# Convolution taps moved from TensorE to VectorE and GpSimd, relu to ScalarE, in a state-space, attention and feed-forward kernel

## Chip, cores and metric

The kernel runs on one core of a Trainium2 chip. The metric is the device time of one execution in microseconds (us), the median of several runs. The core's engines are TensorE (PE in the profile; PEld is its weight load), VectorE (DVE), ScalarE (ACT), GpSimd (POOL) and SyncE (SP), which issues the transfers. Each takes its instructions strictly in its own order and meets the others at semaphores.

## What is computed

The input is `x` of 8 images, 64 x 64 pixels, 96 channels. Layer 0 normalises in groups, projects to 192 inner channels and a gate `z`, runs a depthwise 3 x 3 convolution, a selective scan in four directions, a norm, the gate and an output projection. Layer 1 is a linear attention and a feed-forward network (96 to 384 to 96) with values rounded to 8-bit and 16-bit floats. Cut to what the change touches:

```python
xc = lax.conv_general_dilated(xc, conv_w, (1, 1), 'SAME',
        dimension_numbers=('NCHW', 'OIHW', 'NCHW'), feature_group_count=D_INNER)
xa = jax.nn.silu(xc + conv_b[None, :, None, None])
...
def _qlinear(x, W, b):
    y = q_acc(jnp.einsum('bsk,nk->bsn', q_mul(x), q_mul(W)))
    return q_acc(y + q_mul(b))
h = jax.nn.relu(_qlinear(x, W1, b1))
y = _qlinear(h, W2, b2)
```

## The kernel before

Each image goes through two stages. The scan stage (about 1290 us) walks 16 tiles of 24 scans: VectorE scans, GpSimd multiplies, ScalarE takes exponentials, TensorE sums. The tail (about 250 us) holds the norm and gate, the output projection, four half layer norms (`layer_norm(n)`), attention and the feed-forward network. Into it the convolution of the next image is woven. The convolution of image 0 stands in a prologue of its own, and the tail of image 7 has no convolution in it.

The convolution works in 16 groups a image. Group r = 2c + t is a chunk c of 8 rows x 64 pixels (512 columns) of channel half t. For each group:

- TensorE (`conv`) multiplies by the input projection alone into bank 7 (tap 4's weights, L523). ScalarE copies this to `in_out[:, r % 8]` in SBUF (`copy_in`, L819), the projected input without a tap weight.
- TensorE makes four whole taps 0, 2, 6, 8 (L528) in fp32, with the projection folded into the weights, into bank 4 + r % 3, and two 64-column edge rows (L531, L533), which the chunked `in_out` can't give. A fp32 matmul is two instructions in the trace, so eight L528 instructions are four taps.
- VectorE (`conv_taps`, L1127) adds taps 4, 3, 5, 1, 7 into that bank, one multiply-and-add each, with `in_out` shifted by a pixel or a row. Each waits for the one before.
- ScalarE (`take_conv`, L825) applies silu and frees the bank. The next image's first projections wait for all 16 groups (L545).

The orders are written by hand. On VectorE, group 0 of the next image stands in the wait of `layer_norm(1)` for its squares, group 1 behind the wait for the Gram matrix (L1296 to L1298), group 2 ahead of the attention additions, group 3 in `layer_norm(3)`, groups 4 to 6 before the feed-forward loop, and one group in each of its eight turns (two, 14 and 15, in the last). On ScalarE `copy_in` and `take_conv` are placed to match, among copies that other engines wait for.

A turn c of the feed-forward loop: TensorE `up(c + 1)` (L760, three matmuls into banks 0 to 2), group 7 + c of `conv`, then the down matmuls (L775), which wait for the fp8 copies of turn c and for ScalarE's L1033 of the turn before. ScalarE rounds three tiles to 16 bits (`round_h`, L1019), runs `copy_in` and `take_conv`, and then takes the down result (L1033). VectorE runs relu(c + 1) (L1336, bias and max on 16-bit data), a group of taps, the bias (L1350) and the residual (L1354). GpSimd casts to fp8 (L1427).

## Time and profile before

| | us |
|---|---|
| median of 3 runs | 12411.17 (12405.62 to 12420.23) |
| the profiled execution | 12403.48 |
| its span, first to last instruction | 12401.7 |
| VectorE busy | 11360.7 (92%) |
| TensorE busy | 10175.0 (82%) |
| GpSimd busy | 9685.0 (78%) |
| ScalarE busy | 5529.7 (45%) |
| mean granted TensorE clock | 0.921 of 2.4 GHz |

Busy shares over the span say little of the tail, which is a sixth of the time and has other limits than the scan stage. The readings below are therefore by stretches and by the order of instructions in time. A row of the view by time merges consecutive instructions of a line; the difference of two starts is the pace, which is a little shorter than the busy time of a single one since their ends overlap. The profile was taken of one execution, 7.7 us under the median.

### The profile page before, as it was taken

The page shows a single profiled execution, that of the slowest core. Times are in us where ns is not written, and L with a number is a line of the kernel's source. Part 1 is how long each engine was busy: PE and PEld are TensorE (multiplying, and loading weights), DVE is VectorE, ACT ScalarE, POOL GpSimd, SP SyncE. Part 2 cuts the span into 40 slices and gives each one's busy share as a digit, 9 for nine tenths or more (in the row PEclk, how much of TensorE's full clock was granted, in tenths as well). Part 3 has the DMA queues.
Part 4 walks back from the last instruction along what each step waited for, and adds up shares of the span by engine and source line. Part 5 has one row for each costly group of instructions (what it writes and reads, how often), then busy time and mean ns, then how long its engine had stood idle before and what let it go on. Part 6 is the DMA issues. An engine that isn't in the chain of part 4 may idle for free.

```text
span 12401.7 us, 104817 instructions
## 1 busy us (share of the span) xinstructions
PE 10175.0 (82%) x25904; PEld 3697.1 (30%) x25904; DVE 11360.7 (92%) x7742; ACT 5529.7 (45%) x7011; POOL 9685.0 (78%) x4292
## 2 busy tenths in 40 slices
PE   6888878888788888888878888888887888878887
PEld 2222232222322233222332223322233222322223
DVE  7999889998899988999789997899978999799997
ACT  3444444444444444444444444444444444444443
POOL 4999649996599955999559995699946999479994
PEclk8999989999899998999989999899998999989998
DMA  3666436664366643666446663466634666346663
GB/s 108 197 199 198 143 107 197 197 199 137 112 198 200 198 128 121 198 199 199 121 129 197 197 198 116 136 198 198 198 108 143 198 198 198 99 153 198 199 198 89
DMA packets 587171, 2078.45 MB, mean 168 GB/s; under 512 B 86861, under 2 KB 87405, under 8 KB 583335
## 3 DMA queue, kind: packets, MB, share of 16 engines
q1 hardware_dynamic: 586502, 2071.12, 55.6%
q8 instruction: 227, 3.72, 0.1%
q14 instruction: 442, 3.61, 0.1%
HBM read 2041.42 MB, written 29.36 MB: 167 GB/s over the span
## 4 chain that ended last, share of the span: by engine, by line
POOL 54%; issue 21%; PE 13%; DVE 9%; ACT 2%; POOLq 0%; DMA 0%; DVEq 0%; SPq 0%; ACTq 0%
POOL work L1394 38%; POOL work L1404 11%; DVE work L1194 4%; POOL both L1378 4%; PE ps L528 3%; PE ps L602 1%; PE ps L673 1%; DVE ps L1127 1%; PE ps L737 1%; DVE ps L1176 1%; PE ps L523 1%; PE ps L656 1%; PE ps L662 1%; PE ps L657 1%; PE ps L663 1%
## 5 line engine op out<-in xcount | busy, mean ns | idle before, releaser
L1394 POOL TENSOR_TENSOR work<-work 128x1024 f32<-128x1024 f32 x3072 | 7166.4, 2356 | 712.4 <-DVE work L1194 709.4
L600 PE MATMUL ps<-work,ident 128*128 128x512 f32 x8192 | 4023.6, 626 | 0.0
L1194 DVE TENSOR_TENSOR_SCAN work<-work,carry,ps 128x1024 f32<-128x1024 f32 x1728 | 3953.7, 2328 | 0.0
L587 PE MATMUL ps<-stack,sel_b 96*128 96x512 bf16 x4608 | 1495.1, 409 | 1883.6 <-DVE work L1194 1852.3
L883 ACT ACTIVATE work<-both,a_neg 128x1024 f32<-128x1024 f32 x2304 | 2576.8, 1142 | 1033.8 <-DVE work L1194 1003.4
L1176 DVE TENSOR_TENSOR ps<-both,ps 128x1024 f32<-128x1024 f32 x2304 | 2713.3, 1214 | 166.9 <-PE ps L587 152.9
L878 ACT ACTIVATE ps<-both,a_neg 128x1024 f32<-128x1024 f32 x768 | 858.8, 1118 | 3947.8 <-DVE work L1194 3947.2
L600 PEld LDWEIGHTS ps<-work,ident 128*128 128x128 f32 x8192 | 1654.8, 202 | 1637.7 <-issue 1406.5
L602 PE MATMUL ps<-work,fold 128*64 128x512 f32 x4096 | 2008.0, 631 | 0.0
L1404 POOL TENSOR_TENSOR work<-both,work 128x1024 f32<-128x1024 f32 x768 | 1805.8, 2351 | 10.2 <-issue 9.2
L587 PEld LDWEIGHTS ps<-stack,sel_b 96*128 96x128 bf16 x4608 | 284.0, 99 | 3696.0 <-DVE work L1194 3444.0
L1194 DVE TENSOR_TENSOR_SCAN work<-ps,carry,work 128x1024 f32<-128x1024 f32 x576 | 1340.8, 2328 | 29.5 <-POOL work L1404 13.1
L1427 POOL CAST work<-work 128x512 fp8e5<-128x512 f16 x192 | 116.6, 645 | 1562.3 <-DVE work L1336 1557.9
L1194 DVE TENSOR_TENSOR_SCAN work<-work,ps 128x1024 f32<-128x1024 f32 x576 | 1282.9, 2268 | 0.0
L602 PEld LDWEIGHTS ps<-work,fold 128*64 128x64 f32 x4096 | 535.4, 143 | 1197.8 <-issue 1123.9
L1378 POOL TENSOR_TENSOR both<-both,xa 128x1024 f32<-128x1024 f32 x128 | 334.2, 2611 | 398.3 <-DVE both L1157 398.3
L1127 DVE SCALAR_TENSOR_TENSOR ps<-work,taps,ps 128x504 f32<-128x504 f32 (+2 forms) x640 | 462.7, 725 | 124.1 <-PE ps L707 55.6
L528 PE MATMUL ps<-padded,wconv 96*128 96x512 f32 x1024 | 496.2, 630 | 0.6 <-ACT xb L825 0.6
L1194 DVE TENSOR_TENSOR_SCAN work<-ps,work 128x1024 f32<-128x1024 f32 x192 | 435.8, 2270 | 20.7 <-POOL work L1404 15.3
L611 PE MATMUL ps<-y,ident 128*128 128x512 f32 (+1 forms) x768 | 441.5, 658 | 0.0
L1157 DVE SCALAR_TENSOR_TENSOR both<-dt,ps 128x1024 f32<-128x1024 f32 x256 | 306.1, 1196 | 66.0 <-ACT dt L857 66.0
L1378 POOL TENSOR_TENSOR both<-both,xb 128x1024 f32<-128x1024 f32 x128 | 334.0, 2609 | 24.0 <-DVE both L1157 24.0
(158 smaller groups left out, 7242.7 us busy)
## 6 DMA issues: line engine op xcount, KB each, us to landing
work<-bc SPq DMA_DIRECT2D x2560, 512.0 KB, 4.2
work<-bc SPq DMA_DIRECT2D x2560, 256.0 KB, 4.8
bc<-proj SPq DMA_DIRECT2D x128, 128.0 KB, 3.5
both<-in_x SPq DMA_DIRECT2D x8, 1536.0 KB, 9.5
work<-in_x SPq DMA_DIRECT2D x8, 1536.0 KB, 6.3
out<-y SPq DMA_DIRECT2D x8, 1536.0 KB, 5.1
y<-in_conv_w SPq DMA_DIRECT2D x1, 864.0 KB
sel_b<-in_sel_b SPq DMA_DIRECT2D x1, 576.0 KB
```

Of the source, the lines that this page charges most:

```text
L528: mm = pe.matmul(bank(acc), wconv[:, tap, cols], xn[:, c * RT + dy:c * RT + dy + RT, dx:dx + WW], start=(tap == PE_TAPS[0]), stop=False)
L587: m = pe.matmul(bank(2 * x_pair(u) + q), sel_b[:, u, :], stack[0:96, tile.s % 2, q * T:(q + 1) * T], start=True, stop=True)
L600: m = pe.matmul(bank(YB + q), ident[:, :], p, start=(u == 0), stop=(u == U0 - 1))
L602: m = pe.matmul(ps[0:DH, YB + q, :], fold[:, :], p, start=(u == U0), stop=(u == U - 1))
L878: act.activation(pair(2 * x_pair(u)), src, ACT.Exp, scale=scale).then_inc(dp_ready, 1)
L883: act.activation(da[:, v_index(u) % DR, :], src, ACT.Exp, scale=scale).then_inc(da_ready, 1)
L1127: dve.scalar_tensor_tensor(out=dst, in0=src, scalar=taps[:, t, tap:tap + 1], in1=dst, op0=ALU.mult, op1=ALU.add).then_inc(conv_tap, 1)
L1176: dve.tensor_tensor(x_, du[:, half_of(u), :], x_, ALU.mult).then_inc(mult_done, 1)
L1194: dve.tensor_tensor_scan(scan_order(h[:, u % HR, :], tile.k), scan_order(decay, tile.k), scan_order(new, tile.k), 0.0 if tile.first else c ...
L1378: pool.tensor_tensor(shaped(du[:, half, :], k), shaped(delta[:, half, :], k), tile_of(xb if half else xa, slice(0, P), k, tile.pos), ALU.m ...
L1394: pool.tensor_tensor(c_, h[:, u % HR, :], c_, ALU.mult).then_inc(p_done, 1)
L1404: pool.tensor_tensor(x_, du[:, half_of(u), :], x_, ALU.mult).then_inc(xp_ready, 1)
```

## The change

Whole taps 0 and 2 leave TensorE. VectorE takes them (in one multiply-and-add each), and TensorE gets a 64-column row for each at the top edge of the chunk, so that three rows at the top and one at the bottom remain. Taps 4 and 3 leave VectorE. GpSimd multiplies the group by each tap's weight (two `tensor_scalar` into `dt` and `du[:, 1]`, idle in the tail) and adds them; VectorE adds the sum to the bank at the end of its group. So VectorE has six instructions a group where it had five. The relu and its bias go from VectorE to ScalarE, behind each set of three roundings in `round_h`. GpSimd's order in the tail is groups 0 to 6, then the casts one turn ahead of the taps. The number of set-up instructions is the same.

```diff
-PE_TAPS, EDGE_TAPS, DVE_TAPS = [0, 2, 6, 8], [1, 7], [4, 3, 5, 1, 7]
+PE_TAPS, TOP_TAPS, LAST_TAP = [6, 8], [0, 1, 2], 7
+DVE_TAPS, POOL_TAPS = [5, 1, 7, 0, 2], (4, 3)
+DVE_OPS, POOL_OPS = len(DVE_TAPS) + 1, len(POOL_TAPS) + 1
...
-                    pe.matmul(ps[:, acc, 0:WW], wconv[:, 1, cols], xn[:, c * RT, 1:1 + WW],
-                              start=False, stop=False)
-                    pe.matmul(ps[:, acc, T - WW:T], wconv[:, 7, cols], xn[:, (c + 1) * RT + 1, 1:1 + WW],
+                    for tap in TOP_TAPS:
+                        pe.matmul(ps[:, acc, 0:WW], wconv[:, tap, cols], xn[:, c * RT, tap:tap + WW],
+                                  start=False, stop=False)
+                    pe.matmul(ps[:, acc, T - WW:T], wconv[:, LAST_TAP, cols], xn[:, (c + 1) * RT + 1, 1:1 + WW],
                               start=False, stop=True).then_inc(conv_ready, 1)
...
                         act.copy(h16[:, r % 6, :], bank(r % 3)).then_inc(h_rounded, 1)
+                    for m_ in range(HM):
+                        r = HM * c + m_
+                        act.wait_ge(h_rounded, b * PER["h_rounded"] + r + 1)
+                        if r >= 6:
+                            act.wait_ge(h8_ready, b * PER["h8_ready"] + r - 5)
+                        act.activation(h16b[:, r % 6, :], h16[:, r % 6, :], ACT.Relu, bias=b1[:, m_:m_ + 1])\
+                            .then_inc(h_relu, 1)
...
                         dve.scalar_tensor_tensor(out=dst, in0=src, scalar=taps[:, t, tap:tap + 1], in1=dst,
                                                  op0=ALU.mult, op1=ALU.add).then_inc(conv_tap, 1)
+                    dve.wait_ge(conv_tap, m * PER["conv_tap"] + DVE_OPS * r + len(DVE_TAPS))
+                    dve.wait_ge(pool_tap, m * PER["pool_tap"] + POOL_OPS * (r + 1))
+                    acc = bank(4 + r % 3)
+                    dve.tensor_tensor(acc, acc, tap_sum(r), ALU.add).then_inc(conv_tap, 1)
...
-                        dve.tensor_scalar(h16b[:, r % 6, :], h16[:, r % 6, :], b1[:, m_:m_ + 1], 0.0,
-                                          ALU.add, ALU.max).then_inc(h_relu, 1)
...
+            def conv_taps(m, groups):
+
+                for r in groups:
+                    t = r % 2
+                    if r >= 2:
+                        pool.wait_ge(conv_tap, m * PER["conv_tap"] + DVE_OPS * (r - 1))
+                    pool.wait_ge(in_copied, m * PER["in_copied"] + r + 1)
+                    pool.sem_inc(passed, 1)
+                    middle, left = POOL_TAPS
+                    pool.tensor_scalar(tap_sum(r), in_out[:, r % 8, :], taps[:, t, middle:middle + 1], None,
+                                       ALU.mult).then_inc(pool_tap, 1)
+                    pool.tensor_scalar(tap_part(r), in_out[:, r % 8, :], taps[:, t, left:left + 1], None,
+                                       ALU.mult).then_inc(pool_tap, 1)
+                    pool.wait_ge(pool_tap, m * PER["pool_tap"] + POOL_OPS * r + 2)
+                    dst, src = shifted(tap_sum(r), tap_part(r), left)
+                    pool.tensor_tensor(dst, dst, src, ALU.add).then_inc(pool_tap, 1)
...
+                if more:
+                    conv_taps(b + 1, range(0, 7))
+                to_fp8(0)
+                for c in range(NT):
+                    if c + 1 < NT:
+                        to_fp8(c + 1)
+                    if more:
+                        conv_taps(b + 1, range(7 + 9 * c // 8, 7 + 9 * (c + 1) // 8))
```

## Rows read from the trace of the kernel before

**Rows 1.** Stretches: length, busy time (count) of each engine, granted clock, DMA share, GB/s
```profile
150.00:1440.00 1290.00, 1054.58 (x2451) 357.35 (x2451) 1246.92 (x730) 586.11 (x683) 1182.99 (x507) 0.92 0.66 196
1440.00:1710.00 270.00, 229.78 (x805) 107.03 (x803) 175.10 (x239) 113.02 (x202) 31.90 (x32) 0.87 0.13 44
...
1644.00:1650.00 6.00, 6.00 (x31) 3.28 (x30) 5.83 (x11) 3.28 (x8) 1.78 (x3) 1.00 0.00 1
```

**Rows 2.** VectorE by time, norms and attention of image 0: start, length, instruction
```profile
1548.71 1.76 DVE L1284 TENSOR_TENSOR work<-work 128x1536 f32<-128x1536 f32 x1 [0.69 <-ACT work L961]
...
1554.46 3.77 DVE L1127 SCALAR_TENSOR_TENSOR ps<-work,taps,ps 128x512 f32<-128x512 f32 x5 [0.20 <-DVE work L1278]
...
1584.98 0.55 DVE L1260 TENSOR_TENSOR work<-work,ps 128x384 f32<-128x384 f32 x1 [0.92 <-PE ps L737]
...
1604.27 3.77 DVE L1127 SCALAR_TENSOR_TENSOR ps<-work,taps,ps 128x512 f32<-128x512 f32 x5 [0.20 <-DVE work L1278]
...
1614.29 11.12 DVE L1127 SCALAR_TENSOR_TENSOR ps<-work,taps,ps 128x512 f32<-128x512 f32 x15
```

**Rows 3.** VectorE by time, the feed-forward loop of image 0
```profile
1631.04 3.77 DVE L1127 SCALAR_TENSOR_TENSOR ps<-work,taps,ps 128x512 f32<-128x512 f32 x5 [2.60 <-PE ps L533]
...
1636.97 3.76 DVE L1127 SCALAR_TENSOR_TENSOR ps<-work,taps,ps 128x512 f32<-128x512 f32 x5
1640.64 0.55 DVE L1350 TENSOR_TENSOR y<-y,b 128x384 f16<-128x384 f16 x1
...
1641.70 1.27 DVE L1336 TENSOR_SCALAR work<-work,b 128x512 f16<-128x512 f16 x3
1642.89 3.76 DVE L1127 SCALAR_TENSOR_TENSOR ps<-work,taps,ps 128x512 f32<-128x512 f32 x5
...
1671.37 3.77 DVE L1127 SCALAR_TENSOR_TENSOR ps<-work,taps,ps 128x512 f32<-128x512 f32 x5
1676.11 3.77 DVE L1127 SCALAR_TENSOR_TENSOR ps<-work,taps,ps 128x512 f32<-128x512 f32 x5 [0.97 <-PE ps L533]
```

**Rows 4.** TensorE by time, one turn of that loop
```profile
1638.63 3.59 PE L528 MATMUL ps<-padded,wconv 96*128 96x512 f32 x8
1642.06 0.33 PE L531 MATMUL ps<-padded,wconv 96*128 96x64 f32 x2
1642.23 0.39 PE L533 MATMUL ps<-padded,wconv 96*128 96x64 f32 x2
```

**Rows 5.** Groups by line and shape: count, busy us, mean ns of one
```profile
L1229 DVE TENSOR_TENSOR y<-y,ps 128x512 f32<-128x512 f32 x64 | 44.0, 688 | 165.3 <-PE ps L657 165.3
```

**Rows 6.** ScalarE by time: a copy in the norms, the loop's entry
```profile
1548.52 0.57 ACT L819 COPY work<-ps 128x512 f32<-128x512 f32 x1
...
1621.77 0.69 ACT L825 ACTIVATE xb<-ps,conv_b 128x512 f32<-128x512 f32 x1 [1.07 <-DVE ps L1127]
1622.35 3.02 ACT L1019 CAST work<-ps 128x512 f16<-128x512 f32 x6
```

**Rows 7.** Single lines of GpSimd: durations in ns, min/median/max
```profile
L1427 POOL CAST work<-work x192: 608/614/936, 1625.8 to 12391.5; 128x512 fp8e5<-128x512 f16 x192
L1394 POOL TENSOR_TENSOR work<-work x3072: 2329/2355/2403, 176.4 to 12216.3; 128x1024 f32<-128x1024 f32 x192
```

**Rows 8.** Last image's feed-forward loop by time: GpSimd, and VectorE beside it
```profile
12375.41 2.11 POOL L1427 CAST work<-work 128x512 fp8e5<-128x512 f16 x3 [1.60 <-DVE work L1336]
...
12376.09 0.95 DVE L1350 TENSOR_TENSOR y<-y,b 128x384 f16<-128x384 f16 x1
...
12377.85 1.25 DVE L1336 TENSOR_SCALAR work<-work,b 128x512 f16<-128x512 f16 x3
12379.02 0.95 DVE L1350 TENSOR_TENSOR y<-y,b 128x384 f16<-128x384 f16 x1
```

**Rows 9.** VectorE by time, last group of the prologue's convolution
```profile
141.75 3.77 DVE L1127 SCALAR_TENSOR_TENSOR ps<-work,taps,ps 128x512 f32<-128x512 f32 x5 [0.97 <-PE ps L533]
```

**Rows 10.** Groups by line: ScalarE's table loads for silu, one image's share two
```profile
L825 ACT ACT_TABLE_LOAD x15 | 19.2, 1283 | 0.3
```

More of the change, by code:

```diff
@@ L267, in bass_vmamba_attn_ffn @@
         conv_tap = sem("conv_tap")
+        pool_tap = sem("pool_tap")
         conv_act = sem("conv_act")
@@ L369, in by_row, with shifted, tap_sum, tap_part @@
             return ap if k % 2 == 0 else ap.rearrange("p w h -> p h w")
+        def shifted(dst, src, tap):
+            dy, dx = tap // 3 - 1, tap % 3 - 1
+            dst, src = (a.rearrange("p (h w) -> p h w", w=WW) for a in (dst, src))
+            return (dst[:, max(0, -dy):RT - max(0, dy), max(0, -dx):WW - max(0, dx)],
+                    src[:, max(0, dy):RT - max(0, -dy), max(0, dx):WW - max(0, -dx)])
+        def tap_sum(r):
+            return dt[:, r % 2 * T:(r % 2 + 1) * T]
+        def tap_part(r):
+            return du[:, 1, r % 2 * T:(r % 2 + 1) * T]
         def scan_order(ap, k):
@@ L1058, in _ @@
             step(dve.tensor_copy(wconv[:, 4, :], w_in))
-            for tap in PE_TAPS + EDGE_TAPS:
+            for tap in PE_TAPS + TOP_TAPS + [LAST_TAP]:
                 step(dve.tensor_tensor(wconv[:, tap, :], w_in, cw[:, tap, :], ALU.mult))
@@ L1119, in conv_taps @@
                     for e, tap in enumerate(DVE_TAPS):
[L1120 to L1124 removed]
+                        dst, src = shifted(bank(4 + r % 3), in_out[:, r % 8, :], tap)
                         if e:
[L1126 removed]
+                            dve.wait_ge(conv_tap, m * PER["conv_tap"] + DVE_OPS * r + e)
                         dve.scalar_tensor_tensor(out=dst, in0=src, scalar=taps[:, t, tap:tap + 1], in1=dst,
                                                  op0=ALU.mult, op1=ALU.add).then_inc(conv_tap, 1)
+                    dve.wait_ge(conv_tap, m * PER["conv_tap"] + DVE_OPS * r + len(DVE_TAPS))
+                    dve.wait_ge(pool_tap, m * PER["pool_tap"] + POOL_OPS * (r + 1))
+                    acc = bank(4 + r % 3)
+                    dve.tensor_tensor(acc, acc, tap_sum(r), ALU.add).then_inc(conv_tap, 1)
             channel_stats(0)
@@ L1327, in image @@
                 to_e5m2(1)
-                def relu(c):
-                    for m_ in range(HM):
-                        r = HM * c + m_
-                        dve.wait_ge(h_rounded, b * PER["h_rounded"] + r + 1)
-                        if r >= 6:
-                            dve.wait_ge(h8_ready, b * PER["h8_ready"] + r - 5)
-                        dve.tensor_scalar(h16b[:, r % 6, :], h16[:, r % 6, :], b1[:, m_:m_ + 1], 0.0,
-                                          ALU.add, ALU.max).then_inc(h_relu, 1)
                 if more:
                     conv_taps(b + 1, range(4, 7))
-                relu(0)
                 for c in range(NT):
-                    if c + 1 < NT:
-                        relu(c + 1)
                     if more:
@@ L1417, in image, with to_fp8 @@
                             new_state(t, u)
-                for c in range(NT):
+                def to_fp8(c):
                     for m_ in range(HM):
```

13 lines of the change are left out of this document (4 added, 9 removed).

## The prediction, made before the changed kernel had run

> **What bounds the kernel now.** I read the busy times by stretch first, then each engine's instructions in order of time through one tail, then single lines for the prices. The scan stage takes 1290 of every 1538 us or so, and nothing of the change runs in it; its scans and products stay as they are [rows 1]. All that can move is the tail of seven images, the prologue, and the tail of the last image. In the tail as a whole no engine is full, TensorE being busy 230 of 270 us and VectorE 175 [rows 1]. So I went by time. In the norms VectorE works its instructions one behind the other, with groups 0, 1 and 3 of the next image's taps among them (group 1's row is like the two shown): the chain runs through these groups [rows 2]. Groups 4 to 6 follow without a gap. In the feed-forward loop a turn takes 5.92 us (1636.97 to 1642.89), and VectorE has no idle time in it, as 3.67 + 1.06 + 1.19 = 5.92 for taps, bias with residual, and relu [rows 3]. TensorE is also full there: 6.00 of 6.00 us busy at the full clock, against 3.28 for ScalarE and 1.78 for GpSimd [rows 1]. Two engines are balanced, so relieving one alone gives nothing. The reader should see that TensorE's relief is large and VectorE's is the difference of two numbers.
>
> **TensorE.** Eight L528 instructions pace at 3.43 us, so two whole taps less save 1.72 us a group; two more 64-column rows at 0.17 each cost 0.34 [rows 4]. The turn of 5.92 becomes 4.54 on TensorE, and it stops being the bound if its clock stays. In the norms its convolution work already lies beside VectorE's, so the relief there is worth nothing.
>
> **VectorE's taps.** Before, the five cover 512, 504, 504, 448, 448 columns and pace at 3.67. After, they cover 504, 448, 448, 441, 441, about 0.05 less for the first, and the addition of GpSimd's sum follows. The trace has no addition of SBUF to PSUM of just this kind; L1229 (one input in SBUF, one in PSUM, 512 columns) takes 0.688 [rows 5], and a tap has a mean pace of 0.73 (3.67 / 5). At a pace some 0.07 under its busy time, as the others have, the addition costs 0.62, and it could be 0.7 if the additional waits cost something. The group grows by 0.6 us (0.55 to 0.7), to 4.28.
>
> **Relu.** VectorE loses 1.19 us a turn [rows 3]. ScalarE gets three activations with a bias pointer. Its silu with such a pointer takes 0.69 [rows 6]; the plain casts pace at 0.49 (six in 3.02). I take 0.60 a relu as pace, 1.8 for three, between 1.5 and 2.1. ScalarE's turn then has 3.28 + 1.8 = 5.1 us, under VectorE's. But in ScalarE's order the relus stand ahead of `copy_in`, for which TensorE's next group, VectorE's taps and GpSimd's all wait. Within a steady turn this is covered: from the end of a group of taps ScalarE does its silu (0.7), L1033 (0.5, what is left of 3.28), three casts (1.5), three relus (1.8) and the copy (0.6), 5.1 us together, and that copy is wanted only by the group after the next, a turn and 1.06 us later.
>
> **GpSimd.** No multiplication by a scalar stands in the trace. From below, a one-input cast of 512 columns takes 0.61; from above, a two-input product of 1024 takes 2.355, half of it 1.18 [rows 7]. I take 0.61 for each multiplication, since they have one input, and 1.18 for the sum: 2.6 us a group with two hops, 3.7 at the upper end. With the casts (1.78) a turn has 4.4 us, or 5.5. In a group VectorE wants the sum only 3.7 us after it began, and GpSimd may begin when the input is copied, at the same time or before. I price the wait at zero; at 3.7 it would begin to show.
>
> **What GpSimd's work does to VectorE's.** This is the term I weigh most. In images 0 to 6 bias and residual take 1.06 together (1640.64 to 1641.70) while GpSimd is idle [rows 3]. In the last image the same pair takes 1.76 (12376.09 to 12377.85) beside GpSimd's casts, and L1350 itself 0.95 in place of 0.55 [rows 8]. Both read two operands from SBUF. The taps and the new addition read only one from there, and I charge nothing to them. The GPSIMD Engine Reference of the Trainium skill (the table at its head) states that GpSimd shares its SBUF interfaces with VectorE, with contention for VectorE instructions that have two SBUF inputs; by that rule, the rows of the last image agree. After the change GpSimd's taps of a group start once its input is copied, which is just about when VectorE ends the group before and comes to bias and residual. They will collide in every turn: +0.70. The loop's turn becomes 5.92 - 1.19 + 0.6 + 0.7 = 6.03 us, or 5.33 without contention.
>
> In the norms the same holds for the 1536-column subtractions and products (L1278, L1284), 1.76 us each with two inputs from SBUF. `copy_in` of group 0 stands beside L1284, at 1548.52 to 1549.09 against 1548.71 to 1550.47 [rows 2, 6], and GpSimd starts right behind it. By ScalarE's order six of the eight such instructions get a GpSimd group beside them, three of them for about half their length, and two casts as well. At the ratio 1.76 / 1.06 less one, a fully covered one would lose up to 1.1 us, so 6 to 7 us is the ceiling for an image, and zero the floor. GpSimd's group covers only 2.6 us, the collision slows both, and the single residual add slowed less than the bias did; I take 3.0.
>
> **Sum for one image, against the profiled execution.**
> - Groups 0, 1 and 3 on the chain: 3 x 0.6 = +1.8. Group 2 is hidden: VectorE behind it waits for TensorE anyway, 0.92 us at its third attention addition and as much at the later ones [rows 2].
> - Contention in the norms: +3.0.
> - From the start of group 4 to that of group 7: before 1631.04 - 1614.29 = 16.75, in which VectorE did three groups, six relus, and waited 2.60 for TensorE [rows 2, 3]. After, it runs over ScalarE: two groups 8.6, silu 0.7, casts, relus, casts, relus 1.5 + 1.8 + 1.5 + 1.8, and the copy 0.6: 16.5. TensorE's group 7, which starts on its low clock, may add 0.5. I count 0.
> - Seven turns from group 7 to group 14: before 1671.37 - 1631.04 = 40.33 (the last turn had no relu) [rows 3]; after 7 x 6.03 = 42.2: +1.9.
> - Groups 14 and 15: before 4.74 + 3.77 = 8.51, paced by TensorE; after 2 x 4.3 = 8.6: +0.1.
>
> Together +6.8 us, seven times: +48. What comes after, the projections at the tail's end, is unchanged.
>
> **Prologue and last image.** In the prologue groups come every 4.74 us, 3.77 of VectorE and 0.97 of waiting for TensorE [rows 9]; they would come every 4.3, with the first one a little earlier: 16 x 0.43 = -6.5 or so. In the last image's loop the turn is 2.93 (12376.09 to 12379.02) [rows 8], and ScalarE's would be 1.5 + 1.8 + 0.4 = 3.7 (L1033 at a little under its half us), with two sets of relus ahead of the first L1033: +2 + 6 x 0.75 = +6.5. These cancel. For the relu alone the Trainium skill speaks against the change: ScalarE: Activation LUTs (Rules for kernel authors) says to use VectorE for relu and not ScalarE. The last image is where that costs something here; in the loops with convolution ScalarE has the room.
>
> The sum is 12403.5 + 48 = 12451 for the profiled execution, and as that stood 7.7 under the median, 12459 for the median.
>
> **Rivals.**
> 1. No contention that counts: GpSimd's work falls beside taps, or costs little. For: the overlap depends on a few tenths of a us of ScalarE's order. Against: in the last image it shows in every turn. Then an image has 1.8 + 0 + 0 - 3.0 (7 x 5.33 = 37.3) + 0.1 = -1.1, seven times -8: 12403 by the median. Not slower. It decides from the point where bias with residual stays at 1.06 and L1284 at 1.76.
> 2. With rival 1, the relus cost ScalarE next to nothing, so that VectorE and not ScalarE bounds the entry into the loop: group 7 starts 12.9 instead of 16.5 us behind group 4's start (16.75 before). That gives -1.1 - 3.9 = -5.0 an image, -35 over seven, and with the last image's 6.5 not lost 12370: faster. Each 0.1 us of a relu is worth 0.6 an image, and below 0.2 us a relu it decides; silu at 0.69 and casts at 0.49 [rows 6] speak against it.
> 3. GpSimd becomes the bound: if a scalar multiplication costs as much as a product, its turn is 5.5, and the collision stretches it beyond 6.3. Then +0.3 to 0.5 a turn and waits at the new addition: +25 over the forecast, about 12485.
> 4. The clock falls. TensorE would idle over 1 us of a 6 us turn. At half rate its turn would be about 8.6 us, 2.6 more than 6.03, seven turns, seven images: +127, so 12590 with the rest. Against: in the scan stage TensorE was busy 1054.58 of 1290 us, 82%, and the granted clock was 0.92 [rows 1]; in the turn it would be 4.5 of 6.0, 75%.
> 5. The relu changes ScalarE's tables in each turn, two loads a turn between it and silu, of 1.283 us each [rows 10]. The turn becomes over 7.5 us: +90 or more. ScalarE: Activation LUTs (Table sets: the hidden batching unit) of the Trainium skill says that relu is in every set; no run here shows it.
>
> **How the numbers follow.** The forecast with contention, between +25 and +70, has 0.54, rival 1 has 0.24, rival 2 0.04, rival 3 0.09, rival 4 0.06 and rival 5 0.03. Likeliest is 12459. The lower end takes in rival 1, 12398; the upper one takes in rival 3 and the ceiling of the norms' term, 12515. Left out are rivals 2, 4 and 5 and the edges, under 0.2. A difference within 0.2% (25 us) can't be told from none, so slower means over 12436: most of the forecast's case and rivals 3 to 5, 0.64. Faster means under 12386, rival 2 and a little of rival 1: 0.06. Within: 0.30.
>
> **What would show it.** VectorE's group at 4.28 pace with an addition of 0.69. Bias with residual at 1.7 to 1.8 in place of 1.06, and L1284 longer than 1.76 beside a GpSimd group. A turn of 6.0. GpSimd's multiplication at 0.61. Group 7's start gated by `copy_in`, not by L533. The full clock in the loop. The forecast is wrong if the turn is 5.3 or below, if VectorE waits for GpSimd at the new addition, or if TensorE shows the half clock in the loop.

## The result, and the profile after

The changed kernel takes 12522.45 us (median of 4 runs, 12489.85 to 12529.27), and in the same comparison the kernel before took 12408.58: a ratio of 1.0084, with an interval of 1.0071 to 1.0097. The forecast was 12459, with a range up to 12515. The direction was right, and the time came out 63 us above the forecast and 7 above the range. The profiled execution took 12529.27, its span is 12527.5, and its mean granted clock 0.904 of 2.4 GHz. The executions of this kernel fall into two groups: of the eight timed in two comparisons, seven lie between 12519.72 and 12529.27 and one is at 12489.85. This matters below.

Where the 126 us between the two profiled executions are (starts of the same instruction in each, subtracted):

| stretch | before | after | difference | forecast |
|---|---|---|---|---|
| up to the first instruction of the scan stage on VectorE (delta) | 165.0 | 196.3 | +31.3 | -6.5 |
| tail of an image, first of seven | 234.05 | 245.91 | +11.9 | +6.8 |
| tails of seven images | 1641.1 | 1721.7 | +80.6 | +48 |
| tail of the last image | 170.8 | 176.5 | +5.8 | +6.5 |
| eight scan stages | 10424.9 | 10433.0 | +8.1 | 0 |

The first image's tail by the starts of groups of taps: group 0 to 3 takes 53.88 for 49.81 (+4.1), 3 to 4 takes 11.11 for 10.02 (+1.1), 4 to 7 takes 17.53 for 16.75 (+0.8), 7 to 14 takes 45.67 for 40.33 (+5.3), and what is left on both sides adds 0.6.

The view of stretches, kernel after (length; busy time and count of TensorE, its weight loads, VectorE, ScalarE, GpSimd; granted clock; DMA share; GB/s), for the prologue, the feed-forward loop and one turn or so of it, answering to [rows 1]:

```profile
90.00:120.00 30.00, 30.00 (x61) 16.12 (x61) 18.94 (x28) 5.63 (x9) 17.94 (x13) 0.50 0.00 0
...
1670.00:1721.00 51.00, 41.24 (x230) 24.94 (x228) 44.11 (x63) 31.57 (x60) 50.33 (x44) 0.86 0.00 1
...
1694.00:1700.00 6.00, 6.00 (x14) 3.13 (x13) 5.46 (x8) 4.83 (x9) 5.92 (x7) 0.50 0.00 1
```

GpSimd's figure in the loop is the one to see: 50.33 us busy of 51.00, where it had 1.78 of 6 in [rows 1]. In the prologue TensorE is busy in all 30 us and has the lower of its two levels, 0.50, 1.2 GHz.

VectorE by time (start, length, engine, line, instruction, count, and in brackets the idle time ahead of it and what ended it): a group of the prologue, norms, entry of the loop, a turn, and the last image; to be laid beside [rows 2, 3, 8]:

```profile
97.23 3.63 DVE L1149 SCALAR_TENSOR_TENSOR ps<-work,taps,ps 128x504 f32<-128x504 f32 x5 [2.46 <-PE ps L552]
...
1582.07 1.76 DVE L1310 TENSOR_TENSOR work<-work 128x1536 f32<-128x1536 f32 x1 [0.69 <-ACT work L980]
...
1634.11 1.21 DVE L1342 CAST work<-work 128x1536 fp8e5<-128x1536 f32 x1 [0.16 <-DVE work L1310]
...
1638.28 1.10 DVE L1302 TENSOR_SCALAR work<-work 128x16 f32<-128x16 f32 x1
1639.41 2.21 DVE L1304 TENSOR_TENSOR work<-work 128x1536 f32<-128x1536 f32 x1
...
1670.46 3.63 DVE L1149 SCALAR_TENSOR_TENSOR ps<-work,taps,ps 128x504 f32<-128x504 f32 x5 [4.38 <-PE ps L552]
...
1680.95 0.70 DVE L1154 TENSOR_TENSOR ps<-ps,dt 128x512 f32<-128x512 f32 x1 [0.80 <-POOL dt L1411]
1681.56 0.88 DVE L1363 TENSOR_TENSOR y<-y,b 128x384 f16<-128x384 f16 x1
1682.47 0.85 DVE L1367 TENSOR_TENSOR y<-work,y 128x384 f32<-128x384 f32 x1
1683.24 3.62 DVE L1149 SCALAR_TENSOR_TENSOR ps<-work,taps,ps 128x504 f32<-128x504 f32 x5
1687.66 0.70 DVE L1154 TENSOR_TENSOR ps<-ps,dt 128x512 f32<-128x512 f32 x1 [0.80 <-POOL dt L1411]
...
12499.51 0.77 DVE L1363 TENSOR_TENSOR y<-y,b 128x384 f16<-128x384 f16 x1 [2.29 <-ACT y L1059]
```

A turn is 1687.66 - 1680.95 = 6.71 us (6.70 on GpSimd, below), where it was 5.92, and 0.80 of it is VectorE waiting at the new addition (L1154) for GpSimd's sum. Bias and residual (L1363, L1367) pace at 1683.24 - 1681.56 = 1.68 for 1.06 before. In the last image VectorE waits for ScalarE's chain of casts and relus, 2.29 us a turn.

GpSimd by time, kernel after, norms and the same turn; before it had only the casts here:

```profile
1582.64 2.61 POOL L1405 TENSOR_SCALAR dt<-work,taps 128x512 f32<-128x512 f32 x1 [96.64 <-ACT work L838]
1585.24 1.56 POOL L1407 TENSOR_SCALAR both<-work,taps 128x512 f32<-128x512 f32 x1
...
1680.87 2.04 POOL L1459 CAST work<-work 128x512 fp8e5<-128x512 f16 x3
1682.90 1.85 POOL L1405 TENSOR_SCALAR dt<-work,taps 128x512 f32<-128x512 f32 x1
1684.73 1.56 POOL L1407 TENSOR_SCALAR both<-work,taps 128x512 f32<-128x512 f32 x1
1686.37 1.25 POOL L1411 TENSOR_TENSOR dt<-dt,both 128x504 f32<-128x504 f32 x1
1687.57 2.04 POOL L1459 CAST work<-work 128x512 fp8e5<-128x512 f16 x3
```

Four items fill the turn: casts 2.04, multiplications 1.85 and 1.56, sum 1.25, 6.70 us from 1680.87 to 1687.57. The view of single lines (durations in ns, min/median/max) gives the price that the forecast had to guess, beside the cast's of [rows 7]:

```profile
L1405 POOL TENSOR_SCALAR dt<-work,taps x128: 1553/1850/3010, 65.7 to 11024.9; 128x512 f32<-128x512 f32 x128
L1407 POOL TENSOR_SCALAR both<-work,taps x128: 1552/1560/2253, 67.2 to 11026.5; 128x512 f32<-128x512 f32 x128
```

TensorE by time, kernel after, a group of the prologue and one of the loop, for [rows 4]:

```profile
76.44 2.02 PE L541 MATMUL ps<-padded,wconv 96*128 96x512 f32 x2
78.25 3.62 PE L546 MATMUL ps<-padded,wconv 96*128 96x512 f32 x4
...
83.26 1.17 PE L541 MATMUL ps<-padded,wconv 96*128 96x512 f32 x1
...
1666.05 3.46 PE L546 MATMUL ps<-padded,wconv 96*128 96x512 f32 x4
...
1671.35 1.02 PE L541 MATMUL ps<-padded,wconv 96*128 96x512 f32 x2
1672.21 1.88 PE L546 MATMUL ps<-padded,wconv 96*128 96x512 f32 x4
...
1675.93 1.02 PE L541 MATMUL ps<-padded,wconv 96*128 96x512 f32 x2
```

The same four matmuls of L546 take 3.62 us in the prologue and 1.88 in the loop. In the prologue a group comes every 6.82 us (83.26 - 76.44); before it was 4.74, with twice as many whole taps.

ScalarE by time, the turn:

```profile
1681.69 0.69 ACT L844 ACTIVATE xa<-ps,conv_b 128x512 f32<-128x512 f32 x1 [1.80 <-DVE ps L1154]
...
1684.06 1.98 ACT L1044 ACTIVATE work<-work,b 128x512 f16<-128x512 f16 x3
1685.91 0.61 ACT L838 COPY work<-ps 128x512 f32<-128x512 f32 x1
```

Three relus pace at 1685.91 - 1684.06 = 1.85, 0.62 each, without a table load between them and silu. ScalarE still idles 1.80 in the turn.

### The profile page after: what moved, and what is told of

Its sections match the earlier page's. It is cut to its first block, busy times and chain, and to the rows that moved or that the text cites. A ratio compares the mean times of both kernels' runs of the same rounds, so it can differ in the third digit from the quotient of the medians.

```text
span 12527.5 us, 105851 instructions
## 1 busy us (share of the span) xinstructions
PE 10175.8 (81%) x25904; PEld 3735.3 (30%) x25904; DVE 11392.8 (91%) x7678; ACT 5639.6 (45%) x7203; POOL 10319.4 (82%) x4676
## 3 DMA queue, kind: packets, MB, share of 16 engines
q14 instruction: 442, 3.62, 0.1%
## 4 chain that ended last, share of the span: by engine, by line
POOL 54%; issue 22%; PE 11%; DVE 10%; ACT 2%; POOLq 0%; DMA 0%; DVEq 0%; SPq 0%; ACTq 0%
POOL work L1425 37%; POOL work L1435 11%; DVE work L1220 5%; POOL both L1391 4%; DVE ps L1149 1%; PE ps L621 1%; PE ps L692 1%; PE ps L756 1%; DVE ps L1202 1%; PE ps L546 1%; PE ps L675 1%; PE ps L681 1%; PE ps L682 1%; PE ps L676 1%; PE ps L701 1%
## 5 line engine op out<-in xcount | busy, mean ns | idle before, releaser
L1405 POOL TENSOR_SCALAR dt<-work,taps 128x512 f32<-128x512 f32 x128 | 251.4, 1964 | 1057.7 <-ACT work L838 1011.1
L1149 DVE SCALAR_TENSOR_TENSOR ps<-work,taps,ps 128x448 f32<-128x448 f32 (+2 forms) x640 | 445.7, 696 | 151.5 <-PE ps L552 73.1
L569 PE MATMUL ps<-xa,wx 128*128 128x512 f32 x512 | 309.4, 689 | 74.3 <-ACT xb L844 74.3
```

Source lines behind the costliest of these rows:

```text
L1149: dve.scalar_tensor_tensor(out=dst, in0=src, scalar=taps[:, t, tap:tap + 1], in1=dst, op0=ALU.mult, op1=ALU.add).then_inc(conv_tap, 1)
```

## The experiments

The change has three parts: GpSimd's taps (P), the two taps taken from TensorE (E), and relu on ScalarE (R). The theory after the first look: GpSimd's turn bounds the loop, and the prologue loses through TensorE's clock. The main rivals: VectorE's own load bounds the loop, and the prologue loses through GpSimd's taps. "Group 7 to 14" below is the first image's, 40.33 before and 45.67 in the changed kernel; "prologue" is the start of the first scan stage, 165.0 and 196.3.

**Spare matmuls in the prologue.** Changed kernel, with two more whole matmuls a group, into a bank that is free then.

```diff
+                    if spare:
+                        for _ in range(2):
+                            pe.matmul(bank(0), wconv[:, 4, cols], interior(c), start=True, stop=True)
...
-            conv(0, range(16))
+            conv(0, range(16), spare=True)
```

> The changed kernel, with two whole matmuls more in each of the 16 groups of the prologue, into bank 0, which nothing reads. It does more work than the changed kernel and the same result. Theory A (TensorE stays on its half clock in the prologue, at 6.83 us a group, because the change left it too little work a group): the full clock comes, a group takes about 5.0 us of TensorE, and the scan stage starts about 29 us earlier (near 168 us instead of 196), with the total about 29 us under the changed kernel. Theory B (the groups wait for one another over the ring of banks and GpSimd, and the half clock comes from that): the group gets longer by the two matmuls, 6.83 + 3.4 = 10.2 us, +55 us in all.

Measured: median 12537.87, ratio 1.0094 (1.0060 to 1.0128), but the four executions are 12578.64, 12577.91, 12497.84 and 12496.01. The profiled one, the slowest, has the half clock throughout its prologue, 10.24 us a group, and 251.8 us to the scan stage. At the full clock a group would take half of that, and 16 x 5.12 = 82 us is just what lies between the two pairs. The mean granted clock of the two longer executions is 0.905 and of the two shorter ones 0.912, which agrees. So neither theory holds as stated: more work on TensorE doesn't cure the clock, and half or full is something that an execution falls into, the same program in both. Only the profiled one shows it directly.

**GpSimd's part alone.** P only: TensorE keeps all its taps, VectorE its relu.

```diff
-PE_TAPS, TOP_TAPS, LAST_TAP = [6, 8], [0, 1, 2], 7
-DVE_TAPS, POOL_TAPS = [5, 1, 7, 0, 2], (4, 3)
+PE_TAPS, TOP_TAPS, LAST_TAP = [0, 2, 6, 8], [1], 7
+DVE_TAPS, POOL_TAPS = [5, 1, 7], (4, 3)
...
+                relu(0)
                 for c in range(NT):
+                    if c + 1 < NT:
+                        relu(c + 1)
```

> The kernel before, with taps 4 and 3 on GpSimd and the addition on VectorE; TensorE keeps its four whole taps and VectorE its relu. Theory A (GpSimd's two scalar multiplications of 1.56 us make its turn of the feed-forward loop 6.7 us): the turn is 6.7 although VectorE has only 3 taps, an addition, the contended pair and the relu, about 5.7; group 7 to group 14 takes 47 us against 40.3 before; in the norms the group is shorter by 0.8 and contention gives 2.5 back. The prologue stays on the full clock at 4.74 us a group. In all about +40 us, 12450. Theory B (the loop is slow from TensorE's clock, which falls when it has too little to do): TensorE has its whole load, keeps the full clock, and the turn stays near 5.9: no more than +10 us in all.

Measured: 12493.86, ratio 1.0072 (1.0055 to 1.0089), group 7 to 14 54.5 us, prologue 165.2 at the full clock. Prologue and clock are as expected, the loop is far longer. VectorE by time, this kernel:

```profile
1642.26 0.70 DVE L1147 TENSOR_TENSOR ps<-ps,dt 128x512 f32<-128x512 f32 x1 [2.70 <-POOL dt L1417]
...
1645.12 2.19 DVE L1142 SCALAR_TENSOR_TENSOR ps<-work,taps,ps 128x504 f32<-128x504 f32 x3
1650.69 0.70 DVE L1147 TENSOR_TENSOR ps<-ps,dt 128x512 f32<-128x512 f32 x1 [3.38 <-POOL dt L1417]
```

GpSimd by time, the same turn:

```profile
1644.44 1.79 POOL L1465 CAST work<-work 128x512 fp8e5<-128x512 f16 x3 [2.21 <-DVE work L1355]
```

The two engines wait for each other in a ring: GpSimd's casts stand ahead of its taps and wait for VectorE's relu; VectorE's relu stands behind the addition, which waits for GpSimd's taps. The turn, 1650.69 - 1642.26 = 8.43, is longer than either engine's work: VectorE idles 3.38 of it and GpSimd 2.21. With relu on ScalarE the ring is open, and the turn of P and R together (below) is 6.70.

**TensorE's part alone.** E only: seven taps on VectorE, relu too.

```diff
-DVE_TAPS, POOL_TAPS = [5, 1, 7, 0, 2], (4, 3)
+DVE_TAPS = [4, 3, 5, 1, 7, 0, 2]
```

> The kernel before, with taps 0 and 2 moved from TensorE to VectorE, seven taps there and none on GpSimd; the relu stays on VectorE. The loop's turn is VectorE's: 7 x 0.73 + 1.06 + 1.19 = 7.35 us, group 7 to 14 about 50 us, the norms +1.45 for each of groups 0, 1, 3 to 6: about +20 us an image, +140 in all. Prologue, by theory A (too little work for TensorE's clock): 6.83 us a group at the half clock without any work of GpSimd, the scan stage from 196 us; total near 12580. By theory B (GpSimd's part slows the prologue): 5.1 us a group, VectorE's pace, the scan stage from about 171 us; total near 12555.

Measured: 12547.66, ratio 1.0114 (1.0097 to 1.0131), a turn of 1681.07 - 1673.71 = 7.36 and a tail of 254.0, as worked out from taps at their pace. The scan stage began at 171.5, with 5.1 us a group, VectorE's own pace. In the prologue this is what the rival said: TensorE has as little to do as in the changed kernel, and its group isn't 6.83. So in these four executions the relief of TensorE didn't bring the loss by itself; whether GpSimd's taps do is asked by the old prologue below.

**Relu alone.** R only, on the kernel before.

```diff
                         act.copy(h16[:, r % 6, :], bank(r % 3)).then_inc(h_rounded, 1)
+                    for m_ in range(HM):
...
+                        act.activation(h16b[:, r % 6, :], h16[:, r % 6, :], ACT.Relu, bias=b1[:, m_:m_ + 1])\
+                            .then_inc(h_relu, 1)
...
-                        dve.tensor_scalar(h16b[:, r % 6, :], h16[:, r % 6, :], b1[:, m_:m_ + 1], 0.0,
-                                          ALU.add, ALU.max).then_inc(h_relu, 1)
```

> The kernel before, with only the relu and its bias moved to ScalarE. The turn of the loop stays at 5.92 us, TensorE's own; the entry, which runs over ScalarE's twelve instructions, takes about the same 16.8 us from group 4 to group 7 (15.3 by ScalarE's work alone); the last image's tail gets 6 us longer, as in the changed kernel (170.7 to 176.5). Theory A: +6 us in all, within 0.1% of before. Rival: the relus ahead of the input copies delay each turn, at +1 us a turn that is +50 us.

Measured: 12411.89, ratio 1.0005 (0.9995 to 1.0014). Group 7 to 14 is 40.33, as before: VectorE is 1.19 us a turn shorter and TensorE, which was full too [rows 1], holds the turn. The last image's tail is 176.52, 5.7 more. Both halves of the forecast's reasoning on R are seen here alone.

**The old prologue.** Changed kernel, but TensorE keeps its four whole taps in the prologue, where VectorE then has three and GpSimd's sum.

```diff
-            conv(0, range(16))
+            conv(0, range(16), [0, 2, 6, 8], [1])
...
-            conv_taps(0, range(16))
+            conv_taps(0, range(16), [5, 1, 7])
```

> The changed kernel, with TensorE keeping the four whole taps 0, 2, 6, 8 in the 16 groups of the prologue (VectorE adds 5, 1, 7 and GpSimd's sum there); everything in the images as in the changed kernel. e1 with more work on TensorE came out with two groups of times, near 12578 and near 12497, and the changed kernel has one time at 12490 beside three at 12520 to 12529: so the half clock in the prologue is something that an execution falls into or not. Theory C (the changed split lets TensorE stay on the half clock through the prologue in some executions, and the whole taps prevent it): all executions at 12490 to 12497, no time at 12520 or over, scan stage from 165 us. Theory D (it comes by chance whatever the split): some at +80 us or so (at the half clock these groups need 8 to 9 us each).

Measured: 12491.74, ratio 1.0066 (1.0052 to 1.0079), all five executions within 12489.81 and 12495.31. The scan stage begins at 163.0. The view of stretches, this kernel:

```profile
90.00:120.00 30.00, 30.00 (x89) 14.61 (x89) 18.41 (x27) 7.81 (x13) 27.46 (x20) 1.00 0.00 0
```

GpSimd's taps are still there (27.46 us busy) and the loss is gone, so GpSimd's taps alone cost the prologue nothing. The loss was seen only where both parts, P and E, were in; whether GpSimd's work helps to keep TensorE at its lower level there isn't shown. TensorE is as busy as in the changed kernel, 30.00 of 30.00, but at 1.00 instead of 0.50.

**The changed kernel again**, in the same comparison as the last.

> The changed kernel as it is, to see the share of executions with the half clock in the prologue. Theory C: two groups of times, near 12490 and 12522, with nothing between. If it was a matter of a chip or a moment: one group.

Measured: 12525.08, ratio 1.0092 (1.0076 to 1.0107), all four between 12519.77 and 12527.68, the prologue at 196.6 in the profiled one. The old prologue is worth 12525.08 - 12491.74 = 33 us, the 196.3 - 163.0 of the traces. The single execution at 12489.85 fits a prologue at the full clock; it was not profiled, so that is argued.

**Without GpSimd.** E and R: seven taps on VectorE, relu on ScalarE, no GpSimd taps.

```diff
-DVE_TAPS, POOL_TAPS = [5, 1, 7, 0, 2], (4, 3)
+DVE_TAPS = [4, 3, 5, 1, 7, 0, 2]
...
-                    dve.wait_ge(pool_tap, m * PER["pool_tap"] + POOL_OPS * (r + 1))
-                    acc = bank(4 + r % 3)
-                    dve.tensor_tensor(acc, acc, tap_sum(r), ALU.add).then_inc(conv_tap, 1)
```

> The changed kernel without GpSimd's part: VectorE adds all seven taps (4 and 3 too), relu on ScalarE, TensorE with two whole taps. Theory A (in the changed kernel GpSimd's turn of 6.7 us is the bound, then VectorE's would be): turn 7 taps in 5.1 + 1.06 = 6.15 us, as nothing contends; group 7 to 14 in 43 us against 45.7; in the norms each group is 0.8 longer than in the changed kernel and contention's 2.5 us go. An image about 9 us over before (changed: 11.9), last image +6; total near 12480. Rival (the turn of the changed kernel is set by ScalarE or by TensorE's clock): the turn stays at 6.7.

Measured: 12507.7, ratio 1.0085 (1.0069 to 1.0100). VectorE by time, this kernel:

```profile
1665.15 5.20 DVE L1148 SCALAR_TENSOR_TENSOR ps<-work,taps,ps 128x512 f32<-128x512 f32 x7
1670.26 0.55 DVE L1358 TENSOR_TENSOR y<-y,b 128x384 f16<-128x384 f16 x1
1670.85 0.56 DVE L1362 TENSOR_TENSOR y<-work,y 128x384 f32<-128x384 f32 x1
1671.32 5.20 DVE L1148 SCALAR_TENSOR_TENSOR ps<-work,taps,ps 128x512 f32<-128x512 f32 x7
```

The turn is 1671.32 - 1665.15 = 6.17: VectorE doing all seven taps itself has a shorter turn than with GpSimd's help (6.70). Bias and residual are back at 0.55 and 0.56, so their growth came from GpSimd's work beside them. The total is only 15 to 18 us under the changed kernel's, and against the profile of the changed kernel again this gain is the prologue's: the scan stage begins at 171.7 for 196.6. The seven tails are 4.6 us longer together (1726.4 for 1721.8). Groups 7 to 14 gain 20.7 us in them, and it is lost again where VectorE's longer group counts, 14.2 us of it between the starts of groups 4 and 7. One of the four executions is at 12536.38, 25 us above the next, with a mean granted clock of 0.902 for 0.905 to 0.906. A prologue at 6.83 a group in place of 5.11 would cost 16 x 1.72 = 27.5 us, so it fits the lower level; it was not profiled.

**One GpSimd tap.** Changed kernel; GpSimd multiplies tap 4 only, and tap 3 and the sum are left out.

```diff
-                    pool.tensor_scalar(tap_part(r), in_out[:, r % 8, :], taps[:, t, left:left + 1], None,
-                                       ALU.mult).then_inc(pool_tap, 1)
...
-                    pool.tensor_tensor(dst, dst, src, ALU.add).then_inc(pool_tap, 1)
```

> The changed kernel with GpSimd's multiplication for tap 4 alone; tap 3 is left out of the convolution. GpSimd's turn has then 2.0 + 1.6 = 3.6 us and can't be the bound. It shows what contention costs by itself. Theory A with contention of bias and residual in each turn: turn 4.35 + 1.7 = 6.0 us, group 7 to 14 in 42 us. If they escape it: 5.35 us, 37.5. If the turn stays near 6.7, GpSimd wasn't the bound.

Measured: 12442.22, ratio 1.0029 (1.0017 to 1.0041); two executions at 12473.07 and 12476.06, four between 12437.10 and 12443.14, which is the prologue's 33 us again (197.0 in the profiled one, at the half clock). Group 7 to 14 is 40.6. VectorE by time, this kernel:

```profile
1681.22 3.62 DVE L1149 SCALAR_TENSOR_TENSOR ps<-work,taps,ps 128x504 f32<-128x504 f32 x5
...
1686.91 3.62 DVE L1149 SCALAR_TENSOR_TENSOR ps<-work,taps,ps 128x504 f32<-128x504 f32 x5
1690.57 0.70 DVE L1154 TENSOR_TENSOR ps<-ps,dt 128x512 f32<-128x512 f32 x1
```

No wait stands ahead of the addition. With GpSimd's work shortened by 2.8 us and VectorE's left alone, the turn falls from 6.70 to 1686.91 - 1681.22 = 5.69, a little under VectorE's own 6.04 as bias and residual no longer both meet GpSimd.

**Products for scalars.** Changed kernel, but GpSimd multiplies with `tensor_tensor` and a repeated column of weights.

```diff
-                    pool.tensor_scalar(tap_sum(r), in_out[:, r % 8, :], taps[:, t, middle:middle + 1], None,
-                                       ALU.mult).then_inc(pool_tap, 1)
+                    pool.tensor_tensor(tap_sum(r), in_out[:, r % 8, :],
+                                       taps[:, t, middle:middle + 1].broadcast_to([P, T]), ALU.mult)\
+                        .then_inc(pool_tap, 1)
...
```

> The changed kernel, with GpSimd's two multiplications by a scalar (tensor_scalar, 1.56 us) written as products with the weight column repeated over the row (tensor_tensor, by the 1.25 us that its addition of 504 columns takes). Same result. Theory A (GpSimd's instructions one after the other are the turn): GpSimd's turn falls by 2 x 0.3 to 6.1 us, where VectorE's 6.04 is as long; group 7 to 14 in 42.5 us against 46; -25 us over seven images. If a product with a repeated column costs as much as the scalar form, no change.

Measured: 12524.12, ratio 1.0095 (1.0079 to 1.0111). GpSimd by time, this kernel, norms and a turn:

```profile
1581.87 2.11 POOL L1405 TENSOR_TENSOR dt<-work,taps 128x512 f32<-128x512 f32 x1 [96.28 <-ACT work L838]
...
1586.27 2.55 POOL L1405 TENSOR_TENSOR dt<-work,taps 128x512 f32<-128x512 f32 x1
...
1688.57 2.12 POOL L1461 CAST work<-work 128x512 fp8e5<-128x512 f16 x3
1690.66 1.34 POOL L1405 TENSOR_TENSOR dt<-work,taps 128x512 f32<-128x512 f32 x1
1691.96 1.03 POOL L1408 TENSOR_TENSOR both<-work,taps 128x512 f32<-128x512 f32 x1
1693.08 1.26 POOL L1413 TENSOR_TENSOR dt<-dt,both 128x504 f32<-128x504 f32 x1
1694.28 2.12 POOL L1461 CAST work<-work 128x512 fp8e5<-128x512 f16 x3
```

The later turns fall to 5.71, where 6.1 was expected, and group 7 to 14 to 43.06, for 42.5 expected. The total doesn't follow: the 2.6 us that the first image's loop gains are lost ahead of it (group 0 is 0.8 us later, group 3 to 4 takes 11.90 for 11.12, and group 4 to 7 takes 18.46 for 17.53), and the tail is 245.66 for 245.91. In the norms VectorE pays more than in the changed kernel. VectorE by time, this kernel, L1310 and L1304 beside GpSimd's work:

```profile
1581.32 1.76 DVE L1310 TENSOR_TENSOR work<-work 128x1536 f32<-128x1536 f32 x1 [0.69 <-ACT work L980]
...
1585.12 2.81 DVE L1304 TENSOR_TENSOR work<-work 128x1536 f32<-128x1536 f32 x1
```

In the changed kernel this first L1304 beside GpSimd's group keeps its 1.76 (1585.98), and that is group 0's 0.8. The casts L1342 and L1345 take 1.56 each, for 1.21 and 1.12, and that is the 0.8 of group 3 to 4; the 0.9 of group 4 to 7 has no cause shown. But the form of GpSimd's instruction doesn't settle who pays: L1310 keeps its 1.76 here too, and GpSimd's product beside it takes 2.11 for 1.03.

**TensorE keeps its taps.** P and R.

```diff
-PE_TAPS, TOP_TAPS, LAST_TAP = [6, 8], [0, 1, 2], 7
-DVE_TAPS, POOL_TAPS = [5, 1, 7, 0, 2], (4, 3)
+PE_TAPS, TOP_TAPS, LAST_TAP = [0, 2, 6, 8], [1], 7
+DVE_TAPS, POOL_TAPS = [5, 1, 7], (4, 3)
```

> The changed kernel, with whole taps 0 and 2 back on TensorE: GpSimd's part and the relu on ScalarE stay. VectorE has three taps and an addition a group, 2.8 us. Theory A: the loop's turn stays at GpSimd's 6.7 us although VectorE has 1.45 us less to do (that part of the change frees nothing that bounds); the norms are 5 to 7 us shorter an image than in the changed kernel; the prologue never stays on the half clock, 4.74 us a group. Images at about +5 over before, total near 12450, with one group of times. Rival (VectorE's six instructions and contention are the turn): turn 5.9, TensorE's, and the total within 10 us of before.

Measured: 12433.76, ratio 1.0019 (1.0010 to 1.0029). Prologue 162.6, tail of the first image 237.3. VectorE by time, this kernel:

```profile
1665.89 0.70 DVE L1154 TENSOR_TENSOR ps<-ps,dt 128x512 f32<-128x512 f32 x1 [2.23 <-POOL dt L1411]
...
1668.18 2.19 DVE L1149 SCALAR_TENSOR_TENSOR ps<-work,taps,ps 128x504 f32<-128x504 f32 x3
1672.59 0.70 DVE L1154 TENSOR_TENSOR ps<-ps,dt 128x512 f32<-128x512 f32 x1 [2.23 <-POOL dt L1411]
```

VectorE has two taps less and TensorE two more, and the turn is the same 6.70: what VectorE saves it waits, 2.23 for 0.80. The granted clock is 1.00 over this loop (1629 to 1678), so TensorE's clock isn't what makes 6.70 either. This is the plainest proof that GpSimd is the bound of the changed loop.

**One tap in the loop.** From the kernel before: tap 0 goes from TensorE to VectorE in groups 7 to 12 only, and relu to ScalarE in images 0 to 6 only. No work for GpSimd.

```diff
+def moved(r, alone):
+
+    return not alone and 7 <= r < 13
...
+                    whole = PE_TAPS[1:] if moved(r, alone) else PE_TAPS
...
+                    own = DVE_TAPS + [0] if moved(r, alone) else DVE_TAPS
```

> A version made from what the runs showed. From the kernel before: relu on ScalarE in images 0 to 6 (it was free there), on VectorE in the last (where it cost 6 us); one whole tap (0) moved from TensorE to VectorE in the groups 7 to 12 of the loop alone, nothing on GpSimd. A turn is 3.67 + 0.73 + 1.06 = 5.46 us on VectorE, 5.23 on TensorE, 5.1 on ScalarE, against 5.92: -2.8 us an image, -19 us in all, 12390. If the input copy behind the relus is late instead, the turn stays at 5.9 and the total at 12410.

Measured: 12381.65 (11 executions, 12378.75 to 12390.50), ratio 0.9979 (0.9969 to 0.9988). VectorE by time, this kernel:

```profile
1653.13 4.48 DVE L1145 SCALAR_TENSOR_TENSOR ps<-work,taps,ps 128x512 f32<-128x512 f32 x6
...
1658.59 4.48 DVE L1145 SCALAR_TENSOR_TENSOR ps<-work,taps,ps 128x512 f32<-128x512 f32 x6
```

A turn of 5.46, where the kernel before has 5.92. The relu leaves 1.19 us of room on VectorE and a tap uses 0.73 of it. The tail of the first image is 232.1 for 234.1.

**The same, with the prologue.** Tap 0 goes to VectorE in the prologue too.

```diff
-    return not alone and 7 <= r < 13
+    return alone or 7 <= r < 13
```

> As e11, with tap 0 moved in the 16 groups of the prologue too: VectorE 4.45 us a group, TensorE 4.05 at the full clock, against 4.74: -4.5 us more, 12386. If TensorE falls into the half clock there with three whole taps, some executions are 45 to 60 us longer.

Measured: 12379.0 (11 executions, 12373.06 to 12384.42), ratio 0.9978 (0.9968 to 0.9987), the scan stage beginning at 160.6, at the full clock. Both versions are about 0.2% faster than the kernel before; between each other they can't be told apart.

## Why the prediction missed its range

**What held.** What bounded the kernel before was read rightly: VectorE and TensorE both full in the loop, so relieving one alone gives nothing (relu alone: 40.33 us, as before). VectorE's group grew as worked out, the addition taking 0.70 where 0.69 was said, and the group without waits (14 to 15) pacing at 1720.49 - 1716.13 = 4.36 for 4.28. A relu on ScalarE paces at 0.62 for 0.60. TensorE's turn, 4.58, was put at 4.54. The contended pair paces at 1.68 for 1.76. The last image lost 5.8 for 6.5. Rival 5 is out: L844 still has its 15 table loads of 1.283 us [rows 10], none in the loop.

**Step that failed: "I take 0.61 for each multiplication, since they have one input".** It measured 1.56 alone and 1.85 where it starts beside bias and residual. The cast was the wrong neighbour; even the upper bound, 1.18 from the 1024-column product, was too low. The range's end was made of an instruction with more inputs, in the belief that fewer can't cost more; the runs with products in its place show that here they do (1.03 to 1.34 for the product in the loop, 1.56 to 1.85 for the scalar form). The sentence of GPSIMD Engine Reference (section 4.1, Engine selection) in the Trainium skill that a one-input operation is "roughly line-rate" on GpSimd pointed the same way as my choice; VectorE's multiply-and-add of that width paces at 0.73, so the measurement disagrees with it for this form and decides.

Worked through with the measured values, GpSimd's work is 2.04 + 1.85 + 1.56 + 1.25 = 6.70, above VectorE's 4.36 + 1.68 = 6.04. So rival 3 is what happened in the loop, by its mechanism and with its sign, VectorE waiting at the addition. Group 7 to 14 grew by 5.3 in the first image and not 1.9, and over the seven images by 39.3 (321.6 for 282.3) where 13.3 was forecast: 26 us, near rival 3's +25. The price went past rival 3's too, which had taken 1.18 for a multiplication. GpSimd's turn was priced in the forecast at 4.4, and the wait at zero. With the old prologue, and so without the other failed step, the time is 12491.74, beside rival 3's 12485.

**Step that failed: "16 x 0.43 = -6.5 or so" for the prologue.** It took TensorE's relief for granted at the full clock. The rival of a falling clock was asked of the loop, with idle time as its cause, and not of the prologue. There the clock never rises: 0.50 from the prologue's first groups to its last, although the rows show TensorE busy in all of it. At that level TensorE's group is 6.82 instead of 3.4, above VectorE's 4.36, so TensorE is the bound and never idles. The price is 33 us against the old prologue, and 38 against the forecast. TensorE: Matmul & The Clock Gate (Part 1) of the Trainium skill says that the throttled state is the default and that activity releases it; the kernel before and the one with the old prologue agree (1.00 in the same stretch with 30.00 us busy of 30.00), and the changed one doesn't, with just as much busy time.

What makes an execution stay at the half clock is open. Where it occurs is known: in seven of eight executions of the changed kernel, all four with products, two of six with one GpSimd tap, two of four with spare matmuls, and by its time perhaps one of four without GpSimd; the profiled ones of the first four kernels show it, and the others are told by their times alone. It was in none of the kernel before, of GpSimd's part, TensorE's part or the relu alone, of the old prologue, or of the last three kernels. So more matmuls don't exclude it, and GpSimd's taps beside four whole taps on TensorE never brought it (19 executions). All kernels in which it came have two whole taps on TensorE. Among these it came in eleven of twelve executions with the whole of GpSimd's work and no spare matmuls, and in at most one of eight without GpSimd's work. But with that work VectorE's pace changes too, 4.36 us a group against 5.11, and no run separates the two. The two kernels with seven taps on VectorE have 0.83 in the profiled prologue, with VectorE as the bound.

**The loop's clock.** "The full clock in the loop" held only in part: the mean was 0.86 between 1670 and 1721, with 0.50 from 1694 to 1700. But rival 4's price wasn't paid, as the turn stayed at 6.7 there (group 7 to 14 takes 45.67, 6.5 a turn), GpSimd setting the pace.

**Entry into the loop.** It was put at 16.5 with 0.5 for TensorE's low clock left out, and "gated by `copy_in`, not by L533". It measured 17.53 in the first image, and VectorE waits 4.38 us for L552, the old L533: TensorE runs the group at its lower level (L546 at 3.46 us for four, 1.88 a group later), as in the row at 1666.05. ScalarE's copy was done 0.9 us before that group of TensorE ended. So the gate was named wrongly, and the sentence on the low clock was right. But the time of an image isn't lost here. From group 4 to 7 the seven images of the changed kernel take 16.73 to 17.69, from 7 to 14 they take 46.47 to 45.51, and the two together are between 63.19 and 63.20 in every one: a longer entry is made good behind it. GpSimd sets the whole, as it has no idle time from its second set of casts on (1667.96 in the first image, behind ScalarE's relus). Before, the two together were 57.0 to 57.5.

**Norms.** The sum, +4.8 to the start of group 4, measured 5.2 in the first image, but not by the term named. L1310, the old L1284, stayed at 1.76. The collision falls on GpSimd itself (2.61 for 1.56 beside L1310) and on other instructions of VectorE: 2.21 for 1.76 at L1304, 1.21 for 0.96 at L1342, and 1.10 for 0.17 at the tiny L1302. Added up along the chain to group 3 these are 0.45 + 0.25 + 0.93, with 0.16 at L1345 and 0.13 at an earlier L1302: 1.9 us, where 3.0 was taken. Two longer groups are 1.4 more. What is left of the 4.1, about 0.8 us, is mostly small waits: VectorE waits 1.04 for 0.69 for ScalarE behind group 0, and 7.96 for 7.67 for TensorE ahead of group 1. That the sum came so near is in part luck, with contention a third smaller than taken, and longer groups and waits in its place.

**The sum again, with what was measured.** Against the forecast of 12451 for a profiled execution: prologue +38, groups 4 to 14 of the seven images +29 (442.3 us for 400.3, where 13.3 more was forecast), the norms up to group 4 +2, what is left of the tails +2, last image -0.7, scan stages +8: 78, against 12529.27 - 12451 = 78. The scan stages' 8 us are no part of the change: in the other profile of the changed kernel they take 10422.7, 2 us less than before.

## What to carry to other kernels

Before giving an idle engine work, find a row of that very operation in some trace; if there is none, the bound must be made so wide that a "simpler" form may cost more than a richer one, and the new turn of the helper must be summed as strictly as that of the engine it helps. When a change takes work off TensorE, ask in every stage, the short ones too, what it costs if the clock comes out at its lower level, and time several executions, as one trace shows only one of the groups. Where two engines are full together, the gain is in moving a little from each to a third that has room, in the right proportion: one relu set to ScalarE and one tap to VectorE gave 0.2%, while the whole change lost 0.8%.

## What was unexpected of the hardware

- GpSimd's `tensor_scalar` with a column of scalars, 128 x 512 in 32 bits, takes 1.56 us, more than its `tensor_tensor` of the same size with a repeated column (1.03 at its shortest) and 2.5 times the cast of 16-bit data (0.61).
- Where GpSimd meets VectorE, either can pay, and the form doesn't decide it. L1310 (1536 columns, two inputs) kept its 1.76 while GpSimd's instruction beside it went from 1.56 to 2.61 in the scalar form and from 1.03 to 2.11 as a product. L1304, alike in shape, went from 1.76 to 2.21 beside the scalar form and to 2.81 beside products. In most of these rows the instruction that started later paid; the L1304 at 1585.98, which kept its 1.76, speaks against it, and no run tests it.
- A 16-column instruction (L1302) can take 1.10 us in place of 0.17 beside GpSimd's work.
- TensorE can stay at 1.2 GHz for over 100 us while its rows show no idle time, and the same program takes one or the other course from one execution to the next, 33 to 82 us apart.
